# Graph and ODE kernel, one core: the adds and the store of the last node tiles

## What was changed

For the last six tiles (74 to 79) GpSimd multiplies yb by gamma and no longer adds it to ob. VectorE adds the steps to ob first, as soon as they and x are there, and then adds yb. The last block, tiles 76 to 79, is stored one tile at a time, each once its second add is done; the block before it is still stored whole.

```diff
--- before.py
+++ after.py
@@ -551,6 +551,10 @@
                 sp.dma_start(ob[0:SPLIT, b], x_rows[j, 0:SPLIT]).then_inc(done, 16)
                 sp.dma_start(ob[SPLIT:P, b], x_rows[j, SPLIT:P]).then_inc(done, 16)
 
+            def store_tile(j, b, w):
+                sp.dma_start(out_rows[j, 0:SPLIT, w], ob[0:SPLIT, b, w]).then_inc(s["stored"], 16)
+                sp.dma_start(out_rows[j, SPLIT:P, w], ob[SPLIT:P, b, w]).then_inc(s["stored"], 16)
+
             def store(j, b):
                 sp.dma_start(out_rows[j, 0:SPLIT], ob[0:SPLIT, b]).then_inc(s["stored"], 16)
                 sp.dma_start(out_rows[j, SPLIT:P], ob[SPLIT:P, b]).then_inc(s["stored"], 16)
@@ -608,8 +612,15 @@
             def nodes(j, b):
                 if has(j, 0, -3 * S):
 
-                    sp.wait_ge(s["o_added"], S * (j - 2))
-                    store(j - 3, 1 - b)
+                    if has(j, 0, -2 * S):
+                        sp.wait_ge(s["o_added"], S * (j - 2))
+                        if not has(j, 0, -S):
+                            sp.wait_ge(s["yx_done"], S * (j - 2))
+                        store(j - 3, 1 - b)
+                    else:
+                        for w in range(S):
+                            sp.wait_ge(s["yx_done"], S * (j - 3) + w + 1)
+                            store_tile(j - 3, 1 - b, w)
                 if has(j, 0, -S):
                     if has(j, 0, -3 * S):
 
@@ -642,7 +653,7 @@
                         steps_load(j - 1)
 
             run_nodes(sp, nodes)
-            sp.wait_ge(s["stored"], 32 * NN)
+            sp.wait_ge(s["stored"], 32 * (NN - 1) + 32 * S)
 
         @block.gpsimd
         def _(pool):
@@ -778,11 +789,12 @@
                         c, w = slot(b, q, -6)
                         pool.wait_ge(s["yn_done"], m + 1)
                         nc.gpsimd.tensor_tensor(yb[:, w, :], yb[:, w, :], gamma_bc[:, :], ALU.mult).then_inc(s["yg_done"], 1)
-                        if w == 0:
-
-                            wait_apart(pool, s[("ob_in", "ob_in1")[c]], loads_by_parity(j + (q - 6) // S, c))
-                        pool.wait_ge(s["yg_done"], m + 1)
-                        nc.gpsimd.tensor_tensor(ob[:, c, w, :], ob[:, c, w, :], yb[:, w, :], ALU.add).then_inc(s["yx_done"], 1)
+                        if has(j, q, 0):
+                            if w == 0:
+
+                                wait_apart(pool, s[("ob_in", "ob_in1")[c]], loads_by_parity(j + (q - 6) // S, c))
+                            pool.wait_ge(s["yg_done"], m + 1)
+                            nc.gpsimd.tensor_tensor(ob[:, c, w, :], ob[:, c, w, :], yb[:, w, :], ALU.add).then_inc(s["yx_done"], 1)
                     if has(j, q, 2):
                         m = n + 2
                         c, w = slot(b, q, 2)
@@ -1677,8 +1689,15 @@
                         m = n - 7
                         c, w = slot(b, q, -7)
                         dve.wait_ge(s["o_up"], m + 1)
-                        dve.wait_ge(s["yx_done"], m + 1)
+                        if has(j, q, -1):
+                            dve.wait_ge(s["yx_done"], m + 1)
+                        else:
+                            dve.wait_ge(s[("ob_in", "ob_in1")[c]], loads_by_parity(j + (q - 7) // S, c))
                         nc.vector.tensor_tensor(ob[:, c, w, :], banks[7][0:P, :], ob[:, c, w, :], ALU.add).then_inc(s["o_added"], 1)
+                        if not has(j, q, -1):
+                            dve.wait_ge(s["yg_done"], m + 1)
+                            dve.wait_ge(s["o_added"], m + 1)
+                            nc.vector.tensor_tensor(ob[:, c, w, :], ob[:, c, w, :], yb[:, w, :], ALU.add).then_inc(s["yx_done"], 1)
                     if isinstance(j, int) and j == 0:
                         for part in ((), (0, 1, 2), (3, 4), ())[q]:
                             deviation(part)
```

## The computation

```python
edge_index = jnp.stack([src, dst])
x = x + _L0_gnn_ref(_layernorm(x, axis=-1), edge_index, edge_attr_64, ...)
x = x + _L0_ffn_ref(_layernorm(x, axis=-1)[None], ...)[0]
# the node end of _L0_gnn_ref, with x there the normalized rows
u = mish(jnp.concatenate([x, agg], axis=-1) @ W3 + b3)
y = x + u @ W4 + b4
return (y - mu) * jax.lax.rsqrt(var + LN_EPS) * gamma + beta
```

## Where the time went without the edit

| | before |
|---|---|
| median of three runs | 1230.02 us |
| profiled execution: its own time | 1229.24 us |
| profiled execution: span of the profile | 1227.5 us |
| TensorE busy | 1132.5 us (92%) |
| VectorE busy | 818.5 us (67%) |
| ScalarE busy | 852.5 us (69%) |
| GpSimd busy | 622.9 us (51%) |

### One profiled run, no edit

How to read it: one execution, slowest core, us unless ns; L and a number is a source line. 1 busy time by engine, 2 the same in 40 slices (tenths; PEclk the granted TensorE clock), 3 DMA queues, 4 the chain that set the end, 5 groups by cost and what they waited for, 6 DMA issues and landing times.

```text
span 1227.5 us, 18878 instructions
## 1 busy us (share of the span) xinstructions
PE 1132.5 (92%) x5343; PEld 909.3 (74%) x5343; DVE 818.5 (67%) x1640; ACT 852.5 (69%) x1376; POOL 622.9 (51%) x743
## 2 busy tenths in 40 slices
PE   0769999999999999999579999999999999999994
PEld 0658888888888888877334688888888888888872
DVE  3657767677676776566638577777777777777763
ACT  2567678677685776755347778878778878778861
POOL 5330533415244141112101467877778778778777
PEclk9979999999999999999679999999999999999998
DMA  8798423324233241242630645656655656655533
GB/s 229 241 341 298 94 54 72 90 44 92 47 79 79 55 92 25 27 116 39 117 80 1 166 108 142 185 156 177 171 153 140 175 157 175 174 159 141 140 107 93
DMA packets 85821, 154.42 MB, mean 126 GB/s; under 512 B 45505, under 2 KB 48775, under 8 KB 78018
## 3 DMA queue, kind: packets, MB, share of 16 engines
q1 hardware_dynamic: 51214, 122.96, 35.7%
q0 software_dynamic: 34560, 30.90, 12.3%
HBM read 100.68 MB, written 52.97 MB: 125 GB/s over the span
## 4 chain that ended last, share of the span: by engine, by line
PE 86%; DVE 4%; ACT 3%; POOL 3%; issue 2%; DMA 2%; POOLq 0%; SPq 0%; DVEq 0%; ACTq 0%
PE bank L1706 33%; PE bank L1748 18%; PE bank L1988 18%; PE bank L1710 5%; PE bank L1984 3%; PE bank L2040 1%; PE bank L1939 1%; PE bank L1930 1%; POOL rows L694 1%; DMA rows<-in_x_dram,dst_cur 1%; PE bank L1774 1%; PE bank L1835 1%; POOL yb L780 1%; DMA xraw<-in_x_dram 1%; PE bank L1775 1%
## 5 line engine op out<-in xcount | busy, mean ns | idle before, releaser
L704 POOL DMA_INDIRECT message_sums<-zsum,sum_row_i x36 | 73.7, 2046 | 204.0 <-DMA message_sums<-zsum,sum_row_i 152.2
L1748 PE MATMUL bank<-fTh,W1h 128*128 128x500 f32 x360 | 139.7, 388 | 2.4 <-DVE fTl L1188 2.4
L1706 PE MATMUL bank<-W4h,uTh 128*125 128x512 f32 x320 | 132.2, 413 | 0.0
L1988 PE MATMUL bank<-xTh,W3ah 128*128 128x500 f32 x320 | 131.3, 410 | 0.0
L796 POOL TENSOR_TENSOR xnb<-xraw,b_bc 125x512 f32<-125x512 f32 x80 | 103.8, 1297 | 49.8 <-DVE Pex L1550 49.8
L1706 PE MATMUL bank<-W4h,uTl 128*125 128x512 f32 x320 | 126.3, 395 | 0.0
L1706 PE MATMUL bank<-W4l,uTh 128*125 128x512 f32 x320 | 126.2, 394 | 0.0
L1988 PE MATMUL bank<-xTh,W3al 128*128 128x500 f32 x320 | 125.8, 393 | 0.0
L1988 PE MATMUL bank<-xTl,W3ah 128*128 128x500 f32 x320 | 125.2, 391 | 0.0
L1748 PE MATMUL bank<-fTh,W1l 128*128 128x500 f32 x320 | 124.7, 390 | 0.0
L1748 PE MATMUL bank<-fTl,W1h 128*128 128x500 f32 x320 | 124.4, 389 | 0.0
(11 more groups left out here) (291 smaller groups left out, 3195.5 us busy)
## 6 DMA issues: line engine op xcount, KB each, us to landing
message_sums<-b_bc SPq DMA_DIRECT2D x20, 1024.0 KB, 11.1
xraw<-in_x_dram SPq DMA_DIRECT2D x40, 448.0 KB
agg<-message_sums SPq DMA_DIRECT2D x20, 896.0 KB
ob<-in_x_dram SPq DMA_DIRECT2D x20, 896.0 KB
out_dram<-ob SPq DMA_DIRECT2D x20, 896.0 KB
steps_in<-sums_by_time SPq DMA_DIRECT2D x60, 62.5 KB
attr<-in_edge_attr_dram SPq DMA_DIRECT2D x20, 125.0 KB
drow_i<-in_dst_dram SPq DMA_DIRECT2D x10, 244.1 KB
```

The source lines that it names most:

```text
L704: nc.gpsimd.indirect_dma_start(message_sums[:, :], bass.IndirectOffsetOnAxis(ap=(sum_row_last if last else sum_row_i)[:, q:q + 1], axis=0) ...
L1706: op = nc.tensor.matmul(to, l, r, start=(m == 0), stop=(m == len(passes) - 1))
L1748: op = nc.tensor.matmul(banks[m][:, 0:R], l, r, start=(n == 0), stop=(n == len(passes) - 1))
L1988: op = nc.tensor.matmul(banks[m][:, 0:R], l, r, start=False, stop=(n == len(passes) - 1))
```

## Forecast, written ahead of the run

The prediction took GpSimd's multiplies and adds to set the pace in the drain, followed by a 1 MB store running alone. Gains of 4.6 us and 2.5 us sum to 7.1, giving 1222.9 us, 8 times in 10 within 1220.6 to 1225.6.

## Measured

Run time went down by 0.52%.

| | before | after |
|---|---|---|
| median of five runs | 1230.02 us | 1224.64 us |
| profiled execution: its own time | 1229.24 us | 1225.09 us |
| profiled execution: span | 1227.5 us | 1223.4 us |
| VectorE busy | 818.5 us | 823.9 us (67%) |
| GpSimd busy | 622.9 us | 617.9 us (51%) |

The ratio of the runs is 0.9948, with a 95% interval of 0.9932 to 0.9965: faster. Of 1230.02 us that is 6.4 us (4.3 to 8.4); the difference of the medians is 5.4 us. The same kernel measured again beside other runs of the one before, on another chip of the kind, gave 0.9938 (0.9922 to 0.9955), and there the medians differ by 7.5 us (1231.82 and 1224.34).

The account below looks back on a forecast made before the run.

Parts of the forecast that it names:

- forecast sum of 7.1: End of the kernel: 4.6 us from VectorE ending earlier plus 2.5 us from the smaller last store.
- The start of the last tile's y: In the drain, the last tile's y was to come about 1.1 us earlier than the 1211.67 of before.
- The four terms given: From the last tile's y on: VectorE 1.6 us, GpSimd's scalars 1.2, two multiplies 2.5, a last add 0.7.
- adds with both inputs in SBUF holding up GpSimd: Last tiles: such adds may delay GpSimd; 0.5 us allowed, moving VectorE's end from 1216.9 to 1217.4.
- The last store: Behind the last add: a quarter as large, about 3.0 us instead of 5.5, a gain of 2.5 us.
- The way to the other side: VectorE's new adds and GpSimd's work exclude each other six times: 12 us against 7.1 gained, 1235 us; chance slower 0.02.

## Looking back

### Why the prediction was right

The forecast was 1222.9 us, in a range of 1220.6 to 1225.6, and 1224.64 us was measured. The main cause of the gain is the one it named. In the last 35 us the kernel waits for GpSimd and then for one store, and the change shortens both: from the start of the last matmul with W3 to the end of the span it was 38.7 us before and 31.8 us after, a gain of 6.9 us against a forecast sum of 7.1. With the adds moved alone this stretch took 34.4 us, and with the tilewise store alone 36.1.

- The start of the last tile's y was forecast 1.1 us earlier, since TensorE holds the first drain tiles back. Counted from the start of the last W3 matmul it came 21.44 us in against 22.91, so 1.5 us earlier. The path was the one named: the last product with W4 stood behind a steps matmul that waited for VectorE's making of the steps' left side, 1.69 us before and 1.19 after.
- From that y on, VectorE's part, GpSimd's scalars, two multiplies and a last add were said to decide. The four terms given add up to 6.0 us, while the clock times given with them are 6.3 us apart (1210.57 to 1216.9), so the sum holds 0.3 us that no term names. Measured were 6.26 us where nothing shut VectorE and GpSimd out, and there the last add started 0.2 us after the end of the second multiply.
- For adds with both inputs in SBUF holding up GpSimd, 0.5 us was allowed. This term was too small, and it looked at one side only. The stretch took 7.55 us, so the exclusion costs 1.3 us. The larger part is VectorE held up by GpSimd. GpSimd's multiply for tile 79 starts at the moment when the multiply for tile 78, which VectorE waits for, ends, so the two collide by the order of the program, and the add took 1.74 instead of 0.69 us. The shift that was 0.23 us longer is the part in the forecast's direction. With the first operand of the last three adds in PSUM instead, x and the steps left out of those tiles, the add took 0.69 us, the shift 0.26, and the stretch from the last W3 matmul to the end of the span 30.4 us.
- The last store was forecast to gain 2.5 us: the time behind the last add fell from 5.5 to 2.8 us, a gain of 2.7.
- The way to the other side was that the new adds and GpSimd's work exclude each other six times over and cost 12 us. The mechanism is there, but one add of the six was stretched, and on the path it cost 1.3 us.

That the sum came within 0.2 us of the measured stretch is in part luck: the y came 0.4 us sooner than forecast, the exclusion cost 0.8 us more than allowed, and the store gained 0.2 us more.

On the exclusion, the Trainium skill, in "SBUF — State Buffer", section "SBUF: two separate sides", says that the port pair which VectorE and GpSimd share is "an exclusive lock, not a bandwidth split", and that a VectorE operation with two SBUF inputs takes it against a GpSimd operation that reads SBUF. The 1.74 us of the add and the 2.08 us of the multiply beside the making of the steps' left side agree. The 0.69 us of the add with one operand in PSUM agrees as well. One case does not: an add with both inputs in SBUF that started inside GpSimd's 0.55 us power on 125x1 numbers took 0.69 us too, and for that instruction the measurement decides.

The measured time lies 1.7 us above the forecast. The medians differ by 5.4 us where the last stretch gained 6.9, and the missing 1.5 us must then lie ahead of that stretch, in a part of the kernel that the forecast took as fixed. The start of the node part wanders: with the kernel before unchanged it lay, as an estimate from the spans, anywhere from 664.1 to 671.1 us in 28 runs, and in the two profiles it was at 664.85 and 667.68 us. In runs on another chip the medians differed by 7.5 us, more than the stretch gained, so the rest has no fixed sign. Nearly all of the 2.8 us between the two profiles is there some 60 us before the node part. Two groups of eight one-column matmuls for y0 took 1.05 us each before and 1.86 us each after, and the first matmul of the next stage started at 605.18 us before and 607.93 after. The granted clock from 600 to 605 us was 0.84 of full speed before and 0.50, the lower of TensorE's two levels, after; from 590 to 600 us it was the other way round, 0.70 before and 0.84 after. What makes the clock and the transfers of that stage fall one way or the other in a run was not tried and stays open.

### What to carry to other kernels

At the end of a pipelined kernel, count what stands behind the last product one after another: each engine's share of the last two tiles, and the size of the last store. When work moves from GpSimd to VectorE beside GpSimd work that stays, look at where each operand lies and which instruction starts first: here an add with both inputs in SBUF, ready at the end of one GpSimd multiply, met the next one in full and took 1.74 instead of 0.69 us. And compare the traces from a common mark next to the change, here the last product with W3, before the medians are read: the loop up to the mark took 523.66 to 523.97 us in eight profiles, while the medians carry a start that wanders by several us.

### What the runs showed of the hardware

- Which of the two is held up went by which started first, and it works both ways. VectorE's making of the steps' left side has both inputs in SBUF. A GpSimd multiply that started before it took its usual 1.26 us and stretched it from 1.04 to 1.90 us; where it started first, it stretched the multiply from 1.27 to 2.08 us. Adds that read one operand from PSUM were not stretched (0.65 to 0.69 us).
- The exclusion is in the kernel before too. Early in its node part VectorE's subtraction for uTl, both inputs in SBUF, starts 0.47 us into a GpSimd instruction and takes 1.36 instead of 0.66 us:

```profile
719.84 1.36 DVE L1671 TENSOR_TENSOR uTl<-u,uTh 128x500 fp32r<-128x500 f32 x1
...
719.37 1.29 POOL L796 TENSOR_TENSOR xnb<-xraw,b_bc 125x512 f32<-125x512 f32 x1
```

- It does not hold for every GpSimd instruction in progress. With the whole change VectorE's add at 1207.86 us started inside GpSimd's 125x1 power (it makes rstd), and took 0.69 us all the same:

```profile
1207.86 0.69 DVE L1700 TENSOR_TENSOR ob<-ob,yb 125x512 f32<-125x512 f32 x1
...
1207.53 0.55 POOL L779 TENSOR_TENSOR rstd<-var_eps,minus_half 125x1 f32<-125x1 f32 x1
1208.18 0.50 POOL L785 TENSOR_SCALAR shift<-mv,rstd 125x1 f32<-125x1 f32 x1
```

- The other way round the power was held up. In the kernel before, a 125x2 power that started 0.14 us behind VectorE's making of the steps' left side took 1.44 instead of 0.70 us:

```profile
714.53 1.06 DVE L1695 TENSOR_TENSOR steps_lhs<-steps_in,steps_lhs 32x500 fp32r<-32x500 f32 x1 [0.33 <-ACT steps_lhs L1119]
...
714.67 1.44 POOL L768 TENSOR_TENSOR rstd<-var_eps,minus_half 125x2 f32<-125x2 f32 x1
```

- With one operand of all six adds in PSUM, GpSimd's multiply came first and VectorE's making of the steps' left side took 0.86 us longer. The last tile's y came 2.3 us later by it (23.8 against 21.4 us after the start of the last W3 matmul): TensorE was idle for 2.01 us, its granted clock then fell (0.70 of full speed from 1210 to 1215 us, against 1.00 with the whole change), and matmuls of the last W4 product took 0.63 instead of 0.39 us.
- The tail behind the last add was 5.5 us for a store of 1.02 MB (500 rows of 2 KB) and 2.8 us for one of 0.256 MB. As an estimate from these two, if both run at one rate, 0.77 MB in 2.7 us is about 285 GB/s and the fixed part is 1.9 us. The pieces differ as well, 8 KB for each partition in the first and 2 KB in the second, and no run keeps them apart. The Trainium skill, in "DMA: Bandwidth & Descriptors", section "Anatomy of one DMA — SWDGE (gpsimd) path", gives a fixed cost of about 2.0 us and 436 GB/s for transfers issued from GpSimd; for these, issued from SyncE, the fixed part comes out alike and the rate lower.
